# Writing most of a layer norm's rows inside the last chunks of the stage ahead of it

**Profiler page.** How to read it: one execution, slowest core, us unless ns; L and a number is a source line. 1 busy time by engine, 2 the same in 40 slices (tenths; PEclk the granted TensorE clock), 3 DMA queues, 4 the chain that set the end, 5 groups by cost and what they waited for, 6 DMA issues and landing times. The chain is left out here.

```text
span 1745.0 us, 35275 instructions; the slowest of 8 cores (1724.7 to 1745.0 us)
## 1 busy us (share of the span) xinstructions
PE 1618.8 (93%) x13796; PEld 1035.2 (59%) x13796; DVE 1184.1 (68%) x2405; ACT 958.2 (55%) x1546; POOL 1088.4 (62%) x996
## 2 busy tenths in 40 slices
PE   6799999999978999999999999999977899999986
PEld 6699999995434444454545454545544466666665
DVE  5899999865678666565556565554036877888866
ACT  3455555557867465666565656665435344444451
POOL 0688888844620666777777777777843455666671
PEclk9899999998989999999999999999987678999998
DMA  8766666303210132323232323230013000000000
GB/s 277 258 205 205 200 210 199 95 20 103 97 43 4 58 122 86 109 83 101 84 109 86 97 86 109 85 101 23 1 28 95 5 1 1 1 2 1 2 1 7
DMA packets 49342, 148.41 MB, mean 85 GB/s; under 512 B 9733, under 2 KB 13893, under 8 KB 48918
## 3 DMA queue, kind: packets, MB, share of 16 engines
q1 hardware_dynamic: 48646, 144.93, 27.5%
q0 software_dynamic: 528, 1.21, 0.3%
HBM read 141.86 MB, written 0.26 MB: 81 GB/s over the span
## 5 line engine op out<-in xcount | busy, mean ns | idle before, releaser
L1251 POOL TENSOR_TENSOR ga_probs_lo<-ga_probs 128x512 f16<-128x512 f32 x512 | 528.1, 1054 | 242.6 <-ACT ga_probs L1394 242.1
L1394 ACT ACTIVATE ga_probs<-ga_pt 128x512 f32<-128x512 f32 x512 | 305.5, 597 | 284.8 <-PE ga_pt L1510 271.9
L1262 DVE CUSTOM_DVE_ANT_0 ga_junk<-ga_pm,ga_nm 128x1024 bf16<-128x1024 f32 x256 | 313.2, 1223 | 218.9 <-PE ga_pm L1465 182.0
L449 POOL TENSOR_TENSOR gat_logits<-gat_logits,gat_nm 128x512 f32<-128x512 f32 x192 | 261.6, 1384 | 107.0 <-DVE gat_logits L498 106.5
L1820 POOL TENSOR_TENSOR sa_probs_lo<-sa_probs 128x1024 f16<-128x1024 f32 (+2 forms) x192 | 215.9, 1136 | 139.8 <-ACT sa_probs L1963 138.5
L1963 ACT ACTIVATE sa_probs<-sa_pt 128x1024 f32<-128x1024 f32 (+15 forms) x256 | 159.6, 624 | 192.8 <-PE sa_pt L1906 191.3
L589 PE MATMUL gat_po<-gat_V,gat_probs 128*128 128x129 f32 x2048 | 263.4, 279 | 0.0
L589 PEld LDWEIGHTS gat_po<-gat_V,gat_probs 128*128 128x128 f32 x2048 | 247.6, 193 | 4.4 <-ACT gat_probs L550 1.3
L1510 PEld LDWEIGHTS ga_pt<-ga_minus,ga_nm 128*128 128x128 bf16 x2048 | 158.0, 97 | 123.7 <-issue 1.4
L1520 PE MATMUL ga_poA<-ga_probs,ga_V 128*128 128x512 bf16 x512 | 200.1, 391 | 0.2
L1510 PE MATMUL ga_pt<-ga_minus,ga_nm 128*128 128x128 bf16 x2048 | 198.5, 218 | 0.0
(11 more groups left out here) (386 smaller groups left out, 2777.6 us busy)
## 6 DMA issues: line engine op xcount, KB each, us to landing
gat_adj<-in_adjT SPq DMA_DIRECT2D x128, 512.0 KB, 4.9
ga_adj<-in_adj SPq DMA_DIRECT2D x128, 512.0 KB, 3.9
in2T<-in_inlayer2T SPq DMA_DIRECT2D x2, 1024.0 KB, 8.9
sa_KS<-sa_khi SPq DMA_DIRECT2D x12, 128.0 KB
sa_QS<-sa_qhi POOLq DMA_DIRECT2D x6, 128.0 KB, 3.4
sa_KS<-sa_klo SPq DMA_DIRECT2D x6, 128.0 KB
sa_causA<-in_causal_rows SPq DMA_DIRECT2D x1, 512.0 KB
sa_NP<-sa_npo SPq DMA_DIRECT2D x12, 32.0 KB
```

Source lines behind the costliest of these rows:

```text
L449: pool.tensor_tensor(L[:, u % LS], L[:, u % LS], NM[:, c % 2, j], ALU.add).then_inc(masked, 1)
L1251: pool.tensor_tensor(Pl[:, n % PSL], Pr[:, n % PSL], high(n), ALU.subtract).then_inc(lows, 1)
L1262: dve.tensor_tensor_reduce(junk[:], pm[:, i % 2], NM[c % 2][:, q // 4, keys], 1.0, -2 * BIG, ALU.subtract, ALU.max, mx[:, c % 2, h, q // 4 ...
L1394: nc.scalar.activation(Pr[:, n % PSL], pt[:, n % 2], ACT.Exp).then_inc(probs, 1)
```

**Old kernel.**

| what | before |
|---|---|
| time, median of 3 (range) | 1732.77 us (1731.93 to 1733.65) |
| profiled execution, its own time | 1746.8 us |
| span of the slowest core in it (all cores) | 1745.0 us (1724.7 to 1745.0) |
| mean granted TensorE clock, cores 0 and 1 / the others | 0.96 / 0.975 to 0.977 |
| busy share TensorE / VectorE / ScalarE / GpSimd | 93% / 68% / 55% / 62% |
| first attention ends, experts' block begins | 382.6 us |
| experts' block ends, norm block of the graph attention begins | 499.1 us |
| that norm block ends, projections begin | 512.3 us |
| graph attention ends, norm block of the self-attention begins | 1294.7 us |
| that norm block ends, projections begin | 1307.8 us |
| ScalarE's table load ahead of each of the three roots | 1.28 us |

**Reference program.**

```python
x = x + gat(layernorm(x), inlayer2, adj, ...)      # masked softmax over 4096 x 4096, values 128 wide
x = x + experts(layernorm(x), ...)                 # shared MLP plus 2 of 4 experts a token, chosen by a gate
x = x + graph_attention(layernorm(x), adj, ...)    # 2 heads, masked softmax over 4096 x 4096
x = x + self_attention_ffn(layernorm(x), ...)      # 4 blocks of 512 tokens, causal, 4 heads x 4 experts

def layernorm(x, eps=1e-05):
    return (x - mean(x, -1)) / sqrt(var(x, -1) + eps)
```

**Patch.** The norm's work is split in two parts. Part 0 has its seven steps, its root and its five steps within the last chunk of the attentions, for 28 of 32 tiles, and its 28 rows are written there between VectorE's other work into a new tile `kept`. In the experts, part 0 covers the 20 tiles of chunks 1 to 5: its steps and its root lie in the last chunk but one, its rows in groups of five in the last two. Part 1 follows at the start of the next stage for the tiles left (4, 4 of the self-attention's; 12 ahead of the graph attention), and TensorE begins with the chunks whose rows are there; ScalarE takes part 1's root behind the first moved chunk. 28 transposes without a use ahead of the experts' norm are taken out. The self-attention's norm loses its block: its transposes and the hidden projection run chunk by chunk in the block of the setup. Half of the graph attention's even mask tile lies in `kept`. The diff, cut to its core:

```diff
+        self.st = self.sb(ctx, "ln_st", [P, 5, NT], F32)
+        self.kept = self.sb(ctx, "kept", [P, NT, D], F32)
...
+    def columns(self, p):
+
+        lo, hi = self.parts[p]
+        return [x[:, lo:hi] for x in (self.mean, self.var, self.std, self.rstd, self.tmp)]
+
+    def centre(self, dve, p):
...
+        dve.wait_ge(self.stats, self.turn * NT + (hi if p == len(self.parts) - 1 else hi - lo))
...
-        dve.wait_ge(self.std_out, self.turn + 1)
-        ch.link(dve.reciprocal(rstd, self.std))
+
+    def root(self, act, p):
+
+        mean, var, std, rstd, tmp = self.columns(p)
+        act.wait_ge(self.var_in, self.at + p + 1)
+        self.k.nc.scalar.activation(std, var, ACT.Sqrt).then_inc(self.std_out, 1)
+
+    def scale(self, dve, p):
+
+        ch = Chain(dve, self.steps, self.at + p, self.LINKS)
+        ch.k = 6
+        mean, var, std, rstd, tmp = self.columns(p)
+        dve.wait_ge(self.std_out, self.at + p + 1)
+        ch.link(dve.reciprocal(rstd, std))
         ch.link(dve.tensor_tensor(tmp, rstd, rstd, ALU.mult))
         ch.link(dve.tensor_tensor(tmp, tmp, var, ALU.mult))
         ch.link(dve.tensor_scalar(tmp, tmp, -0.5, 1.5, ALU.mult, ALU.add))
         ch.link(dve.tensor_tensor(rstd, rstd, tmp, ALU.mult))
-        for t in range(NT):
-            dve.tensor_scalar(self.Y[:, t], self.k.X[:, t], mean[:, t:t + 1], rstd[:, t:t + 1], ALU.subtract,
+
+    def rows(self, dve, lo, hi):
+
+        for t in range(lo, hi):
+            dve.tensor_scalar(self.Y[:, t], self.k.X[:, t], self.mean[:, t:t + 1], self.rstd[:, t:t + 1], ALU.subtract,
                               ALU.mult).then_inc(self.y_done, 1)
 
-    def scalar(self, act, behind=None, sums=None):
-
-        act.wait_ge(self.var_in, self.turn + 1)
-        self.k.nc.scalar.activation(self.std, self.var, ACT.Sqrt).then_inc(self.std_out, 1)
-        for c in range(NC):
-            act.wait_ge(self.turned, self.flip + c + 1)
-            self.k.nc.scalar.activation(self.YT[:, c * CW:(c + 1) * CW], self.pt[:, c % 2], ACT.Copy,
+    def vector(self, dve, p):
+
+        self.centre(dve, p)
+        self.scale(dve, p)
+        done = [] if p == 0 else range(*self.parts[0])
+        for c in self.order:
+            if c * CT not in done:
+                self.rows(dve, c * CT, (c + 1) * CT)
+
+    def scalar(self, act, p, behind=None, sums=None, first=0):
+
+        for i, c in enumerate(self.order):
+            if i == first:
+                self.root(act, p)
+            act.wait_ge(self.turned, self.flip + i + 1)
+            self.k.nc.scalar.activation(self.YT[:, c * CW:(c + 1) * CW], self.pt[:, i % 2], ACT.Copy,
                                         accum_out=None if sums is None else sums[:, c:c + 1]).then_inc(self.moved, 1)
-            if c >= 1 and behind is not None:
-                behind(c - 1)
+            if i >= 1 and behind is not None:
+                behind(self.order[i - 1])
...
+EARLY_TILES = NT - CT
+EXPERT_CHUNKS = (1, 2, 3, 4, 5)
...
+                norm.vector(dve, 1)
 
             @block.scalar
             def _(act):
-                norm.scalar(act, sums=sums)
+                norm.scalar(act, 1, sums=sums, first=1)
...
+            if c == NC - 1:
+                plan += [(14.5, "centre", c, 0), (16.5, "root", c, 0), (18.2, "scale", c, 0)]
+                plan += [(18.6 + 0.42 * t, "row", c, t) for t in range(EARLY_TILES)]
...
-        self.NM0 = k.sb(ctx, "ga_nm0", [P, CT, N], BF16)
+        own = k.sb(ctx, "ga_nm0", [P, CT // 2, N], BF16)
+        kept = k.kept[:].rearrange("p t f -> p (t f)").bitcast(BF16).rearrange("p (t n) -> p t n", t=CT // 2)
+        self.NM0 = [kept[:, t] for t in range(CT // 2)] + [own[:, t] for t in range(CT // 2)]
+        self.both = k.sb(ctx, "ga_nm1", [P, 2, N], F32)
+        self.YT, self.Y = self.both[:, 0], self.both[:, 1].rearrange("p (t f) -> p t f", f=D)
...
-            stage_gat(k, g, a["adjT"])
+            norm = Norm(k, k.kept, parts=((0, EARLY_TILES), (EARLY_TILES, NT)))
+            stage_gat(k, g, a["adjT"], norm)
         with ExitStack() as mid:
             gm = Graph(k, mid)
             with ExitStack() as ctx:
                 gm.stage_first(k, ctx)
-                Y = k.sb(ctx, "moe_Y", [P, NT, D], F32)
-                YT = k.sb(ctx, "moe_YT", [P, N], F32)
-                stage_moe(k, gm, a, Y, YT)
-            stage_graph_attention(k, gm, a)
+                norm.YT = k.sb(ctx, "moe_YT", [P, N], F32)
+                behind = Norm(k, gm.Y, gm.YT, parts=((CT, 6 * CT), (0, NT)), order=(*EXPERT_CHUNKS, 0, 6, 7))
+                stage_moe(k, gm, a, norm, behind)
+            norm = stage_graph_attention(k, gm, a, behind)
...
-                for i in range(28):
-                    nc.tensor.transpose(p1[:, 1, 0:P], k.ident[:], k.ident[:])
                 norm.tensor(pe, gate)
...
-                norm.scalar(act, ahead)
+                norm.scalar(act, 1, ahead, first=1)
...
                     relu1(c, 4)
+                    if c == NC - 2:
+                        behind.root(act, 0)
                     bias_share(c, 1)
                     relu1(c, 0)
...
+                some = range(CT, 6 * CT, CT + 1)
                 for c in range(NC):
                     if c >= 1:
                         dve.wait_ge(summed, TERMS * (BASE_ORDER.index(c) + 1))
+                    if c == NC - 2:
+                        behind.centre(dve, 0)
                     add(c, 0, 1, 3 * c + 1)
                     add(c, 1, 2, 3 * c + 1)
+                    if c == NC - 2:
+                        behind.scale(dve, 0)
+                    if c >= NC - 2:
+                        lo = some[2 * (c - NC + 2)]
+                        behind.rows(dve, lo, lo + CT + 1)
                     for n in range(c * gm.QN // NC, (c + 1) * gm.QN // NC):
                         gm.to_mask(dve, n, gm.NM0)
                     add(c, 2, 0, 3 * c + 2)
                     if c == NC - 1:
                         dve.wait_ge(summed, TERMS * NC)
                         k.tile_stats(dve, range(CT))
+                    if c >= NC - 2:
+                        lo = some[2 * (c - NC + 2) + 1]
+                        behind.rows(dve, lo, lo + CT + 1)
                     add(c, 3, 3, 3 * c + 3)
                     add(c, 4, 4, 3 * c + 3)
...
-        stage_layernorm(k, "ln2", Y, YT, load, st=Pr[:, 0, 0:5 * NT].rearrange("p (i t) -> p i t", i=5),
-                        sums=col_sums)
+        stage_layernorm(k, "ln2", norm, load, sums=col_sums)
+        norm = Norm(k, k.kept, parts=((0, EARLY_TILES), (EARLY_TILES, NT)))
...
+                    if c == NC - 1:
+                        at += [(t0 + 14.2, "centre", c, 0), (t0 + 15.6, "root", c, 0), (t0 + 19.0, "scale", c, 0)]
+                        at += [(t0 + 20.0 + 0.5 * t, "norm_row", c, t) for t in range(EARLY_TILES)]
...
+                            norm.scale(dve, 0)
+                            dve.wait_ge(trans, (NC - 1) * U)
+                        elif what == "norm_row":
+                            norm.rows(dve, i, i + 1)
...
-            with ExitStack() as inner:
-                Y = k.sb(inner, "sa_Y", [P, NT, D], F32)
-                stage_layernorm(k, "ln3", Y[:], YT, load)
             pp = k.ps(ctx, "sa_pp", [P, PP, CW])
             px = k.ps(ctx, "sa_px", [P, OT_N, P])
             pv = k.ps(ctx, "sa_pv", [P, VS, CT, P])
+            norm.YT, norm.pt = YT[:], pv[:].rearrange("p v t f -> p v (t f)")
...
-                    pe.wait_ge(loaded, 48)
-                    for c in range(NC):
+                    def hidden(c):
+
+                        if c == 0:
+                            pe.wait_ge(loaded, 48)
                         if c >= PP:
                             pe.wait_ge(biased, c - PP + 1)
                         nc.tensor.matmul(pp[:, c % PP], HL[:], YT[:, c * CW:(c + 1) * CW], start=True, stop=True).then_inc(proj, 1)
+
+                    norm.tensor(pe, hidden)
...
+                    def bias(c):
+
+                        if c == 0:
+                            act.wait_ge(loaded, 48)
                         g, k0 = c // 2, c % 2 * half
                         act.wait_ge(proj, c + 1)
                         nc.scalar.activation(by_token[:, g, k0:k0 + half], pp[:, c % PP].rearrange("p (k m q) -> p k m q", k=half, q=QSTEP),
                                              ACT.Identity, bias=hb[:]).then_inc(biased, 1)
+
+                    norm.scalar(act, 1, bias, first=1)
+                    bias(NC - 1)
...
+                    norm.vector(dve, 1)
                     dve.wait_ge(biased, NC)
```

More of the change, by code:

```diff
@@ L106, with __init__ @@
     LINKS = 11
-    def __init__(self, k, st, Y, YT, pt):
+    def __init__(self, k, Y, YT=None, pt=None, parts=((0, NT),), order=None):
+        self.order = order or range(NC)
         self.k, self.Y, self.YT, self.pt = k, Y, YT, pt
-        self.turn, self.flip = k.norms, k.turned_norms * NC
```

(61 more changed lines are left out.)

16 lines of the change are left out of this document (6 added, 10 removed).

**Outcome.** The edit cost 1.2% of the run time.

The changed kernel took 1754.32 us (median of 3; 1752.38 to 1754.45) against 1732.35 before, measured beside it: a ratio of 1.0124, 95% interval 1.0106 to 1.0141. The change makes the kernel 22 us slower.

The account below looks back on a forecast made before the run. Only stage ends and starts were taken as touched, each seam summed by itself: 3.5 + 6.5 + 3 us lost, 0.7 + 3.5 + 2.8 gained, about 6, trimmed to 5 for buffers. From 1732.8 us: 1738 us, range 1729 to 1745.

Parts of the forecast that it names:

- The step that failed: Experts' start: first projection, begun at 388.51, moves up only to where the weights land; 0.5 to 1 us gained, summed as 0.7.
- a root and 28 rows in its last chunk: First attention's last chunk: ScalarE's root with two table loads, VectorE's steps and rows, and slowed GpSimd end it 3.5 us later.
- a root in front of a relu: Experts, as kept describes: ScalarE stands over 5 us at the new root and gives back under 1; about 4.5 us lost.
- ten rows in VectorE's tail: Experts' end: ten rows lie in VectorE's busy tail and cost 2 us.
- The norm block ahead of the graph attention: Behind the experts: copies of turned tiles set the pace from the block's start, ending near 508.5 instead of 511.95; 3.5 us gained.
- the merged setup of the self-attention: Self-attention's setup: turns and projections in one pass, about 1.9 us a chunk, end near 1313.5, not 1316.3; 2.8 us gained.
- The second attention: Second attention: the same root and rows cost ScalarE and GpSimd 3 us.
- The strongest way to a faster kernel: Probabilities queued ahead absorb both attention roots and rows, experts lose only 3 us; ends near 1729. Faster was given 0.25.

**Why the prediction was wrong.**

The change writes most of a norm's rows, and its root, in the last chunks of the stage ahead. I had forecast 5 us slower, 1738 us, at most 1745; it became 22 us slower, 1754.3. The direction was right, the size was not. Three costs make the outcome: 9.4 us in the experts' last two chunks, 8.7 at the experts' start and 6.5 in the first attention's last chunk. The first and the third were forecast, too small; the second was not forecast at all.

**The main cause** of what was missed, and the largest single one of the losses, is TensorE's clock at the experts' start, 8.7 us. The change takes out 28 transposes that had no use but to keep TensorE busy, and lets it begin with transposes whose rows are there. It then stands for the stage's weights, 3.97 us in core 4 and 6.24 in core 2. Behind that the granted clock is 0.50, the 1.2 GHz level, and chunks follow each other every 4.16 us instead of 2.14; in core 4 it stayed so past 408 us. With nothing but the 28 transposes put back, the weights landed no earlier, TensorE stood 0.92 us, the clock stayed at 1.00, and the stretch from the first attention's last statistics to those of the experts' chunk 5 went from 105.3 to 95.8 us (96.6 before). The Trainium skill says in "TensorE: Matmul & The Clock Gate", section "Why this matters for your kernels", that an idle gap between bursts of matmuls brings the clock back to its lower level; by that rule the long stand for the weights costs and the short one does not, and at this place the traces of all eight cores agree.

**The step that failed** was this one of the forecast: the first projection "can move up only to where the weights land", 0.5 to 1 us gained. It did move up, from 5.9 to 5.0 us behind the block's start. But I took each instruction behind it at its old length, and did not ask what TensorE does until the weights are there. The diff showed the transposes being taken out, and the forecast had no term for them: -0.7 was expected, +8.7 measured, 9.4 of the 17 us missed.

**The first attention.** The step was that a root and 28 rows in its last chunk end the stage 3.5 us later; it was 6.5. The step had the wrong engine slowed: I reckoned with GpSimd's additions going from 1.27 to 1.72 us, as beside a mask conversion. Beside the rows they took 1.19 us, against 1.16 without. It is VectorE's rows that wait for GpSimd's additions to end (two rows took 1.43 us, ending with an addition); the next logit waits for the rows, and GpSimd waits for that logit. With the rows alone placed behind the last logit the chunk went from 32.1 to 27.3 us. I had also charged the rows to VectorE at 0.26 us, their length in a block in which GpSimd was idle. The remaining 1.7 us belong to the steps, the scaling and the root together; which of them was not tried. With the same edit the experts' start became 4.2 us shorter too, as the clock came back sooner in most cores; why is open, and with the 28 transposes in place as well, nothing of it came on top.

**The experts' last chunks.** The step was a root in front of a relu at 4.5 us, and ten rows in VectorE's tail at 2 us; measured were 6.5 and 2.9. The forecast had ScalarE stand for over 5 us between its relu and the root, and the trace has 5.28: a table load of 1.28 and a wait of 4.00. What I lacked was that VectorE's scaling and its ten rows in the last chunk but one, for which the forecast had no term, cost that chunk as much by themselves: with the root moved alone the chunk stayed at 17.3 us, with VectorE's work moved alone at 17.4, with both at 12.5, against 11.0 before. And TensorE, having stood 3.79 us for the relu, ran its next two projections in 3.62 us instead of 1.88, at a granted clock of 0.54.

**The gains** came near the forecast. The norm block ahead of the graph attention gave 3.0 us up to the first projection where I had 3.5 (the next block then began behind the issue of its loads, not behind the last copy, which I had not seen); the merged setup of the self-attention gave 3.4 where I had 2.8. Counted up to the second attention's chunk 6 the first gain is 1.8 us as a mean over the cores, and 2.5 in core 4; the cores of one execution differ by 3.5 us (before) and 4.4 us (after) in that stretch, and what took the rest was not looked into.

**The second attention** was put at 3 us and cost 1.2. Its rows there are no shorter (nine took 6.89 us), but VectorE has nothing else to do in that chunk, and no engine waits for them. In core 4 TensorE stands once in that chunk, 0.98 us for a probability of ScalarE's behind the root. The same steps, root and rows in two attentions cost 6.5 and 1.2 us: it is what stands behind them in VectorE's list that counts.

The strongest way to a faster kernel had been that probabilities queued ahead hide the roots and rows of both attentions. In the first it fell with the logit that follows the rows in the same list: a queue of finished probabilities does not help a TensorE instruction that waits for that logit itself.

**What to carry to other kernels.**

Before work is moved forward so that an engine can start earlier, ask what that engine does until its other input comes: here it reached a wait for weights 4 us long, came out of it at half clock, and lost about ten times the 0.9 us that starting earlier gave. An instruction without a use may hold up the clock in a tuned kernel, so its removal needs a term of its own in the forecast. Work placed between an engine's other instructions has the length that it takes beside its new neighbours, and costs what other engines wait for the instruction behind it. And where taking one suspect away changes nothing, take two away before acquitting it.

**What the runs showed of the hardware.**

- VectorE's float32 instructions from SBUF to SBUF (a `tensor_scalar` of a row, a `tensor_tensor` of 128x20 or 128x28) that begin beside a GpSimd `tensor_tensor` end only with it, in the rows shown here: those that begin early in it take 0.9 to 1.3 us, where they take 0.18 to 0.35 otherwise. The logits, which read a PSUM operand, took 0.73 to 0.76 us throughout. The Trainium skill's "GPSIMD Engine Reference", section "Specifications", has GpSimd's SBUF interfaces shared with VectorE, in contention with VectorE's two-port modes and with instructions of two SBUF inputs. For the `tensor_tensor` steps, which read two, and for the logits the traces agree, and they add the length of the wait; whether the row's instruction runs in such a mode, no trace shows.
- The granted clock did not come back at once when TensorE was busy again: in core 4, from 400 to 408 us, TensorE was busy for 8.00 of 8 us at a clock of 0.50. Under such a start, cores of one execution differed by 7.8 us (103.2 to 111.0) in the stretch up to the experts' chunk 5, where cores of before differed by 2.2.
- A long stand is not the only thing ahead of a lower clock: in the kernel before, core 4 has a granted clock of 0.66 from 404 to 408 us and of 0.50 from 408 to 412, and TensorE's longest stand there is 0.93 us. No run separates what made it fall.
- A block can end with the DMA queue's engine: the loads ahead of the graph attention were issued from 522.62 to 532.40 us, and the next block began at 532.85, although the last copy was through at 530.4.
